# Six target chunks of 9 and 11 blocks instead of seven of 6, 10 and 8, in a graph-attention kernel

## The edit

The chunks are 9 and five times 11 blocks, where they were 6, five times 10, and 8; so 12 passes do what 14 did. Masks and flat masks take their places from one pool of six (it was a ring of six for masks and one of two for flat masks); a split group takes two places of it. The groups that are split are set by lists: 6 in pass 1, 9 in even and 11 in odd passes, where it was 8 in each pass from pass 2 on. Which compares VectorE takes is set anew. At a turn the sums are copied in the middle of a group, at a group that the pass decides, and only the last group of a pass is done block by block (it was the last two). The products for the values lie in other tiles, the second half's values are made four groups earlier, and the loads at the start have another order. The last chunk is finished in three parts.

```diff
-    MB = 10
+    MB = 11
     MC = MB * P
-    FIRST = 6
+    FIRST = 9
     BLOCKS = [FIRST] + [MB] * ((NT - FIRST) // MB)
-    BLOCKS.append(NT - sum(BLOCKS))
...
-    RING = 6
+    SLOTS = 6
...
-    EARLY = RING
+    EARLY = 4
...
-                   [(a // G + 14, 1, a, a + 8) for a in range(0, NT, 8)])
+                   [(a // G + 10, 1, a, a + 8) for a in range(0, NT, 8)])
...
-    SIDES = [slice(0, BANKS // 2), slice(BANKS // 2, BANKS)]
-
-    RZ = 2
+    SIDES = [slice(0, BANKS // 2), slice(BANKS // 2, BANKS), slice(BANKS, BLOCKS[-1])]
+    SPLIT_FIRST = (9, 12, 15, 18, 22, 26)
+    SPLIT_EVEN = (5, 8, 10, 13, 16, 18, 21, 24, 27)
+    SPLIT_ODD = (5, 7, 9, 12, 14, 16, 18, 21, 23, 25, 27)
     def split(k, g):
-        return k >= 2 and g % 4 == 1
+        if k < 2:
+            return k == 1 and g in SPLIT_FIRST
+        return g in (SPLIT_ODD if k % 2 else SPLIT_EVEN)
+    taker = []
+    taken = []
+    for i in range(NG * NPS):
+        taken.append(len(taker))
+        taker += [i] * (2 if split(i // NG, i % NG) else 1)
+    def place(i):
+        return taken[i] % SLOTS
+    def flat_place(i):
+        return (taken[i] + 1) % SLOTS
+    def groups_out(n):
+        return taker[n - SLOTS] + 1 if n >= SLOTS else 0
...
+    def turn_group(k):
+        return {1: 1, 2: 2}.get(k, 4)
+    def last_groups(k):
+        return 2 if k == LAST else 1
     def dve_share(k, g):
         if k == 0:
-            return 2 if g < EARLY else 1
-        if g % 2 or g == 4:
-            return 2 if k % 2 and g == 21 or k == 1 and g % 8 == 5 else 1
-        return 1 if k % 2 == 0 and g == 16 else 2
+            return 2 if g < EARLY or g % 8 == 6 else 1
+        if split(k, g):
+            return 1
+        if k == 1:
+            return 1 if g in (1, 2, 4, 6, 10, 13, 19, 24, 29) else 2
+        return 1 if g in ((4, 6, 10, 19, 29) if k % 2 else (4, 6, 9, 12, 14, 19, 22, 25, 30)) else 2
...
-            load_xt(0)
+            for k, att in enumerate((att_src, att_dst)):
+                sp.dma_start(att_col[:, k:k + 1], att.rearrange("a h f -> (h f) a")).then_inc(att_loaded, 16)
+            sp.dma_start(w_nat, weight).then_inc(params_loaded, 16)
             sp.dma_start(w_ext[:, 0:F], weightT).then_inc(params_loaded, 16)
-            for b in range(1, NXB):
+            for b in range(NXB):
                 load_xt(b)
...
             def compare(k, g):
                 i = NG * k + g
...
-                if i >= RING:
-                    act.wait_ge(slot_free, i - RING + 1)
+                if groups_out(taken[i]):
+                    act.wait_ge(slot_free, groups_out(taken[i]))
                 d = scores_row(k)
-                for h, t in compares(k, g)[1]:
+                for m, (h, t) in enumerate(compares(k, g)[1]):
+                    if k and g == turn_group(k) and m == 1:
+                        copy_all_lows(k - 1)
...
             def xor_adj(i):
...
                 dve.wait_ge(masks_ready, i + 1)
-                nc.vector.tensor_tensor(flat16[:, splits_before(i) % RZ, :, :, 0:m16],
-                                        masks16[:, i % RING, :, :, 0:m16], group_adj(i),
+                dve.wait_ge(slot_free, groups_out(taken[i] + 1))
+                nc.vector.tensor_tensor(masks16[:, flat_place(i), :, :, 0:m16],
+                                        masks16[:, place(i), :, :, 0:m16], group_adj(i),
                                         ALU.bitwise_xor).then_inc(flat_ready, 1)
...
-                if g == 3:
+                if g == turn_group(k + 1):
                     for n in range(len(pairs(k))):
                         add_halves(k, n).then_inc(bank_free, 1)
```

More of the change, by code:

```diff
@@ L39, in gat_kernel @@
     BANKS = 8
-    assert H == 2 * HP and BLOCKS[-1] == BANKS
+    assert H == 2 * HP and sum(BLOCKS) == NT
     W = FO + 1
@@ L100, in pairs_before @@
         return sum(len(pairs(i)) for i in range(k))
-    SIDES = [slice(0, BANKS // 2), slice(BANKS // 2, BANKS)]
-    RZ = 2
+    SIDES = [slice(0, BANKS // 2), slice(BANKS // 2, BANKS), slice(BANKS, BLOCKS[-1])]
+    SPLIT_FIRST = (9, 12, 15, 18, 22, 26)
+    SPLIT_EVEN = (5, 8, 10, 13, 16, 18, 21, 24, 27)
+    SPLIT_ODD = (5, 7, 9, 12, 14, 16, 18, 21, 23, 25, 27)
     def split(k, g):
-        return k >= 2 and g % 4 == 1
+        if k < 2:
[12 more added lines that the diff above has]
+        return taker[n - SLOTS] + 1 if n >= SLOTS else 0
     def splits_before(i):
-        return sum(split(n // NG, n % NG) for n in range(i))
+        return (taken[i] if i < len(taken) else len(taker)) - i
     def part_of(s, n):
         return next(r for r in range(NP) if PARTS[r][1] == s and PARTS[r][2] <= n < PARTS[r][3])
+    def turn_group(k):
+        return {1: 1, 2: 2}.get(k, 4)
+    def last_groups(k):
+        return 2 if k == LAST else 1
     def dve_share(k, g):
         if k == 0:
-            return 2 if g < EARLY else 1
-        if g % 2 or g == 4:
-            return 2 if k % 2 and g == 21 or k == 1 and g % 8 == 5 else 1
-        return 1 if k % 2 == 0 and g == 16 else 2
+            return 2 if g < EARLY or g % 8 == 6 else 1
[4 more added lines that the diff above has]
+        return 1 if g in ((4, 6, 10, 19, 29) if k % 2 else (4, 6, 9, 12, 14, 19, 22, 25, 30)) else 2
     with ExitStack() as ctx:
@@ L145, in gat_kernel @@
         xt_sb = vals_raw[:, 0:N]
[L146 to L153, removed]
+        feat_first = vals_raw[:, NT * (HP * VT // 2 - HP * FO):].rearrange("p (t f) -> p t f", t=NT)
+        masks_raw = sb("masks_raw", [P, SLOTS * HP * G * MC // 4], F32)
+        masks = masks_raw[:].bitcast(FP8).rearrange("p (r h t m) -> p r h t m", r=SLOTS, h=HP, t=G)
+        masks16 = masks_raw[:].bitcast(U16).rearrange("p (r h t m) -> p r h t m", r=SLOTS, h=HP, t=G)
         adj_raw = sb("adj8", [P, NT, MC // 4], F32)
@@ L157, in gat_kernel @@
         adj16 = adj_raw[:].rearrange("p t m -> p (t m)").bitcast(U16).rearrange("p (t m) -> p t m", t=NT)
-        feat = adj_raw[:, :, FIRST * P // 4:FIRST * P // 4 + F]
+        feat_other = adj_raw[:, :, FIRST * P // 4:FIRST * P // 4 + HP * FO]
         drow_raw = sb("drow", [P, 2, HP * MC], F32)
@@ L163, in gat_kernel, with prods @@
         x_res = sb("x_res", [P, MB, F], F32)
+        def prods(r):
+            home = stage_raw[:] if r % 2 and r < NP - 1 else x_res[:].rearrange("p j f -> p (j f)")
+            return home[:, 0:2 * PX].rearrange("p (k x w) -> p k x w", k=2, w=W)
         s_neg = sb("s_neg", [P, NT, H], F32)
@@ L169, in gat_kernel @@
         flat_w = sb("flat_w", [P, NT, H], F32)
-        pq_exp = sb("pq_exp", [P, 2, NT, H], F32)
+        pq_exp = drow_raw[:, 0, HP * FIRST * P:].rearrange("p (k t h) -> p k t h", k=2, h=H)
         den_inv = sb("den_inv", [P, MB, HP, 1], F32)
@@ L183, in gat_kernel @@
         max_diag = sb("max_diag", [H, H], F32)
-        ones = sb("ones", [H, P], F32)
-        bias_b = sb("bias_b", [P, F], F32)
         setup = drow_raw[:, 1]
@@ L205, in gat_kernel @@
         flat_arg = piece(NT * H).rearrange("p (t h) -> p t h", h=H)
+        ones = piece(P)
+        bias_b = piece(F)
         assert cursor[0] <= HP * MC
@@ L333, in _ @@
             load_scores(1)
-            load_x(0)
             for r in range(2, NP):
@@ L341, in _ @@
                 sp.wait_ge(vals_stored, 16 * (r - 1))
+            load_x(0)
             for k in range(NPS):
@@ L371, in _ @@
             nc.gpsimd.memset(half[:], -0.5).then_inc(half_set, 1)
-            nc.gpsimd.memset(ones[:], 1.0).then_inc(ones_set, 1)
+            nc.gpsimd.memset(ones, 1.0).then_inc(ones_set, 1)
             def load_adj(c, u):
@@ L417, in high_parts, with copy_all_lows @@
                 nc.scalar.activation(
-                    vals_b[:, xs, :, 0:W].rearrange("p x k w -> p k x w"), prods[:, r % 2, :, 0:(b - a) * HP],
+                    vals_b[:, xs, :, 0:W].rearrange("p x k w -> p k x w"), prods(r)[:, :, 0:(b - a) * HP],
                     ACT.Copy, scale=1.0 / LO).then_inc(highs_ready, 1)
+            def copy_all_lows(k):
+                if k:
+                    act.wait_ge(y_ready, k)
+                else:
+                    act.wait_ge(lows_ready, 2 * (NP - 2))
+                for n in range(len(pairs(k))):
+                    copy_lows(k, n)
             def compare(k, g):
@@ L424, in compare @@
                     act.wait_ge(drow_loaded[k % 2], 16 * (k // 2 + 1))
-                if i >= RING:
-                    act.wait_ge(slot_free, i - RING + 1)
+                if groups_out(taken[i]):
+                    act.wait_ge(slot_free, groups_out(taken[i]))
                 d = scores_row(k)
-                for h, t in compares(k, g)[1]:
+                for m, (h, t) in enumerate(compares(k, g)[1]):
+                    if k and g == turn_group(k) and m == 1:
+                        copy_all_lows(k - 1)
                     n = g * G + t
                     hh = half_of(k) * HP + h
```

(73 more changed lines are left out.)

## The computation

```python
h_prime = (x @ weight.T).reshape(n, heads, f_out)
alpha_src = jnp.sum(h_prime * att_src, axis=-1)
alpha_dst = jnp.sum(h_prime * att_dst, axis=-1)
C = alpha_src[None, :, :] + alpha_dst[:, None, :]
tau = adj.T[..., None] * jnp.exp(jnp.maximum(0.2 * C, C))
z = jnp.einsum('mnh,nhf->mhf', tau / jnp.sum(tau, axis=1, keepdims=True), h_prime)
x = layernorm(x + z + bias)
```

## Baseline

| | |
|---|---|
| time, median of 3 | 1433.34 us (1432.49 to 1436.15) |
| the profiled execution's own time | 1428.15 us |
| its span | 1426.3 us |
| TensorE busy | 1360.8 us (95%) |
| VectorE busy | 1362.0 us (95%) |
| ScalarE busy | 1365.1 us (96%) |
| GpSimd busy | 137.3 us (10%) |
| chain that ended last | TensorE 53%, ScalarE 42%, VectorE 2% |
| granted TensorE clock, mean | 0.99 |

### Profiler output for the unedited kernel

How to read it: one execution, slowest core, us unless ns; L and a number is a source line. 1 busy time by engine, 2 the same in 40 slices (tenths; PEclk the granted TensorE clock), 3 DMA queues, 4 the chain that set the end, 5 groups by cost and what they waited for, 6 DMA issues and landing times.

```text
span 1426.3 us, 59092 instructions
## 1 busy us (share of the span) xinstructions
PE 1360.8 (95%) x27550; PEld 1353.4 (95%) x27550; DVE 1362.0 (95%) x1700; ACT 1365.1 (96%) x1240; POOL 137.3 (10%) x136
## 2 busy tenths in 40 slices
PE   6877999999999999999999999999999999999996
PEld 5777989999999999999999999999999999999996
DVE  5999989989999999989999999999999999899997
ACT  3899999999999999999999999999999999999994
POOL 1100110100101100002000002000101001002000
PEclk9899999999999999999999999999999999999998
DMA  8993999538889358899268899278887275794200
GB/s 187 180 201 121 166 135 151 93 87 117 74 108 135 86 136 80 69 127 127 79 136 70 92 109 133 71 136 74 102 118 103 71 136 52 87 136 94 81 3 17
DMA packets 91069, 152.50 MB, mean 107 GB/s; under 512 B 3772, under 2 KB 78152, under 8 KB 90824
## 3 DMA queue, kind: packets, MB, share of 16 engines
q0 software_dynamic: 59136, 67.12, 53.1%
q1 hardware_dynamic: 30944, 80.68, 16.2%
q10 hardware_dynamic: 744, 0.93, 0.2%
HBM read 332.73 MB, written 17.31 MB: 245 GB/s over the span
## 4 chain that ended last, share of the span: by engine, by line
PE 53%; ACT 42%; DVE 2%; issue 1%; DMA 1%; POOLq 0%; ACTq 0%; DVEq 0%; POOL 0%
ACT masks_raw L431 40%; PE psum L852 34%; PE psum L856 12%; PE psum L861 7%; ACT vals L417 1%; DMA drow<-in_L_gnn_weight_dram 1%; DVE masks_raw L515 0%; DVE masks_raw L641 0%; DMA drow<-first_dst_scores_dram 0%; PE psum L821 0%; DVE stage L663 0%; ACT stage L439 0%; DVE flat L599 0%; DVE bn L694 0%; DVE vals L611 0%
## 5 line engine op out<-in xcount | busy, mean ns | idle before, releaser
L852 PE MATMUL psum<-vals,masks_raw 128*128 128x132 f16 (+1 forms) x16384 | 1336.5, 213 | 44.1 <-DVE masks_raw L641 26.8
L431 ACT ACTIVATE masks_raw<-drow,s_steep 128x1280 fp8e4<-128x1280 f32 (+2 forms) x1139 | 1325.5, 1260 | 22.0 <-DMA drow<-first_dst_scores_dram 18.7
L852 PEld LDWEIGHTS psum<-vals,masks_raw 128*128 128x128 fp8e4 x16384 | 1182.1, 96 | 49.0 <-issue 27.0
L856 PE MATMUL psum<-vals,adj 128*128 128x132 f16 x5376 | 960.4, 221 | 0.4 <-issue 0.4
L641 DVE TENSOR_TENSOR masks_raw<-masks_raw,adj 128x2560 uint16<-128x2560 uint16 (+2 forms) x448 | 612.2, 1367 | 13.9 <-issue 13.7
L515 DVE TENSOR_SCALAR masks_raw<-drow,s_neg 128x1280 fp8e4<-128x1280 f32 (+2 forms) x653 | 521.5, 824 | 9.4 <-PE psum L861 7.6
L856 PEld LDWEIGHTS psum<-vals,adj 128*128 128x128 fp8e4 x5376 | 517.7, 96 | 0.5 <-issue 0.4
L861 PE MATMUL psum<-vals,flat 128*128 128x66 f16 x3712 | 234.4, 192 | 1.0 <-issue 1.0
L861 PEld LDWEIGHTS psum<-vals,flat 128*128 128x128 fp8e4 x3712 | 225.1, 96 | 1.2 <-issue 1.1
L376 POOL DMA_DIRECT2D adj<-in_adj_dram x112 | 93.3, 836 | 1156.8 <-PE psum L861 896.7
L861 PE MATMUL psum<-vals,adj 128*128 128x66 f16 x1920 | 190.2, 192 | 0.0
(11 more groups left out here) (63 smaller groups left out, 141.7 us busy)
## 6 DMA issues: line engine op xcount, KB each, us to landing
adj<-in_adj_dram POOLq DMA_DIRECT2D x80, 640.0 KB, 10.8
vals<-vals_dram SPq DMA_DIRECT2D x48, 792.0 KB, 5.0
drow<-dst_scores_dram SPq DMA_DIRECT2D x10, 1280.0 KB, 11.4
vals_dram<-vals SPq DMA_DIRECT2D x16, 792.0 KB, 7.0
adj<-in_adj_dram POOLq DMA_DIRECT2D x16, 512.0 KB, 8.6
adj<-in_adj_dram POOLq DMA_DIRECT2D x16, 384.0 KB, 24.6
vals<-in_xT_dram SPq DMA_DIRECT2D x8, 512.0 KB, 9.3
x_res<-in_x_dram SPq DMA_DIRECT2D x5, 640.0 KB, 6.8
```

The source lines that it names most:

```text
L431: last = nc.scalar.activation(masks[:, i % RING, h, t, 0:width(k)], d[:, h], ACT.Sigmoid, scale=STEEP, bias=s_steep[:, n, hh:hh + 1], satu ...
L852: nc.tensor.matmul(psum[:, bank, o:o + w], masks[:, i % RING, h, t, js], vals[:, n, h, 0:w], start=n == 0 and o == 0, stop=False, skip_gro ...
L856: return nc.tensor.matmul(o, adj8[:, n, js], vals[:, n, :, VA:VT], start=False, stop=n == NT - 1, skip_group_check=True)
```

## Measured

Run time went up by 4.8%.

The changed kernel takes 1504.22 us (median of 4, 1501.05 to 1505.97) where the kernel before takes 1434.69 us on the same chip: a ratio of 1.0478, 95% interval 1.0455 to 1.0501. It is 4.8% slower, about 70 us, where 12 us of gain were forecast.

A forecast was written before the change was run, and what follows sets the result against it. VectorE was to bound the steady passes at 113.9 us of work, about 115 us a pass. Gains and costs of 10 + 2 + 2 - 2 = 12 us off 1433 gave 1421 us, range 1404 to 1437.

The forecast's parts named there:

- VectorE becomes the bound at 113.9 us of work a pass: Steady passes of eleven blocks: compares, ANDs, XORs and finishing give VectorE 113.9 us, against ScalarE's 111.5; ten passes gain 0 to 3 us.
- VectorE would be idle for 1% of a pass: Steady passes: with 1% idle beside VectorE's 113.9 us of work, a pass takes about 115 us, 10.45 a block.
- the relief that was forecast: Steady passes: TensorE gets relief while VectorE becomes the bound; no size was given.
- turns free banks sooner: Turns between passes: freeing banks sooner, together with weights loaded ahead of the inputs, may give 1 to 3 us.
- the other side would be the pool of six places: Mask pool: six places hold some 4.5 groups, VectorE waits 2 us more a pass, 1441 us; slower had chance 0.15.
- the first two passes gain 10 us: Start: ScalarE's 167 compares take 1.151 us each, 52 us more for six block-passes, 8.7 each; about 10 us gained.
- weights loaded ahead of the inputs give 1 to 3 us: Start: loading weights ahead of the inputs, together with turns that free banks sooner, may give 1 to 3 us.
- a tail in three parts costs about 2 us: End of the kernel: finishing in three parts costs about 2 us.
- let ScalarE off with 111.5 us: Steady passes: 103.0 us plus 8.5 for 81 wider compares gives ScalarE 111.5 us a pass, or 10.15 a block.

## Afterwards

### Why the prediction was wrong

**The main cause of the measured outcome is a jam at each turn from one pass to the next.** The change moved VectorE's adds of the sums in PSUM from group 3 to group 4 of the new pass, in all but the first two turns, and cut the places for masks from six with two more for flat masks to six for both. TensorE may not start the pass before the adds. It stood 5.0 us at the turn that was read closely, and 45.4 us in all at nine turns, where the kernel before stood 13.1; meanwhile the six places filled, and VectorE and ScalarE each stood 9.8 us in the 29.6 us from that turn on. With the adds alone moved two groups earlier the kernel took 1450.52 us where the changed kernel takes 1504.22; with ScalarE's copies and the adds both at group 2 it took 1446.64 us. With eight places and the adds left late it took 1446.42 us; that run leaves out some of the adjacency to make room, and with the same left out and six places it took 1500.64. Adds and places are two halves of one cause: late adds make TensorE stand, and few places hand that stand on to the other two engines, which have little to spare. One thing stays open: the change also cut the work that TensorE does block by block at the end of a pass from two groups to one, and no run has that put back or has the adds at group 3, so what each brought to the stand is not shown.

**That VectorE becomes the bound at 113.9 us of work a pass: the work was right, the step from work to time failed.** VectorE's busy time was 113.9 us a pass, and the two sizes behind it came out at 1.613 us for an AND and 1.612 for an XOR, as worked out. But the pass took 123.05 us and not 115. The step that failed is that VectorE would be idle for 1% of a pass: no row stood behind it (in the steady passes before it was busy 200.57 of 207 us, so idle for 3%), and it put the wait at the changed turn at nothing. The order of VectorE's work around the turn had to be laid beside TensorE's end of the pass: at the turn that was read, four ANDs and seven compares of the new pass stand between the last AND of the old pass and the adds. TensorE had ended the pass 9.4 us after the old pass's last AND began, and the adds came 13.7 us after it. TensorE did get the relief that was forecast, but little of it: with copies and adds at group 2 it was busy 222.85 us for the 22 blocks of two passes, 10.1 a block, where it was 10.3 before.

**That turns free banks sooner: this had the wrong sign.** A bank is free when ScalarE has copied its low sums and VectorE has added the high ones. The copies came in time (ScalarE did not wait at them at the turn that was read); the adds, which come last, did not, and TensorE's standing for them grew from 13.1 to 45.4 us.

**That the other side would be the pool of six places, at 2 us a pass and 1441 us: the mechanism was named, but as the less likely case and at about a fifth of its size.** Over ten passes VectorE stood some 9 us a pass for places (87.4 in all) and ScalarE 10 (100.2). It was also not the pool alone: with six places kept and only the adds moved, some 53 of the 70 us were gone.

**That the first two passes gain 10 us: the compares were right, the gain a little high.** ScalarE's 167 compares took 193.1 us, 1.156 each where 1.151 was worked out. VectorE's last AND of the second pass started at 247.28 us where it started at 191.46 before, 55.8 us later where 52 were forecast: 9.3 us for each of the six added block-passes (one block in one pass), which at 10.48 leaves some 7 us of gain. The steady passes lost it many times over.

**That weights loaded ahead of the inputs give 1 to 3 us: they gave nothing.** The chain of waits at the start of the changed kernel (start, length, what):

```profile
2.59 4.06 DMA vals<-in_xT_dram
6.78 3.96 PE psum L873 x32
11.87 3.88 DMA first_dst_scores_dram<-drow
15.77 7.03 DMA drow<-first_dst_scores_dram
```

The first projections start at 6.78 us where they started at 11.32, but the store of the first scores took 3.88 us where it took 1.30, and their load 7.03 where it took 5.03, so that both kernels have the scores at 22.8 us. The load is of nine blocks, 1152 KB, where it was 768 KB for six; why the store took longer was not tried.

**That a tail in three parts costs about 2 us: it came out near that.** From the start of TensorE's last product to the end of the span it is 14.5 us where it was 11.2. The last chunk is also of 11 blocks where it was of 8, so the 3.3 us are not those of the third part alone.

**What stays when the jam is gone.** With eight places and both copies and adds at group 2 the kernel took 1443.26 us, still 0.57% (0.35 to 0.79%) above the kernel before. A pass then takes 116.9 us, 10.63 a block, against 10.48 a block before. By its trace ScalarE sets the pass, and not VectorE, with its compares, 2.3 us of copies, and a wait of 4 to 4.5 us for the last sums; in the steady passes before, it waited some 0.9 us a pass there (7.4 us between 385 and 1213 us). The forecast had let ScalarE off with 111.5 us, which was right for its work, and no wait at its copies; a pass of 116.9 and not 115 is 19 of the 22 us over the forecast. Whether later copies, with eight places and the adds at group 2, would win that wait back was not tried. Fewer XORs were no way out: with eight split groups a pass, VectorE's waits for places grew from 87.4 to 105.0 us and the kernel took 1495.36 us.

The Trainium skill's page "Perfetto Trace Analysis", section "Optimization Strategy", says that the same gap returning on an engine that ought to be full can mean too few buffers. This trace agrees by half: two more places gave back 56 us, but an earlier place in the order for seven adds gave back 53 us with no more room.

### What to carry to other kernels

Where three engines are all full, price a change by the order around the points at which one waits for another, not only by busy time: find the instruction that frees the accumulators and count what stands before it in its own engine's queue. A wait for a free buffer can be an echo: look at what the engine that should empty the buffers was waiting for just before. When a remedy makes such waits vanish, add up all waits of that engine, as some may only have moved (here ScalarE's from the places to the copies). Two remedies that each give back most of the loss (56 and 53 of 70 us), and together little more (60), act on the same jam.

### What the runs showed of the hardware

After TensorE had stood for 5.0 us its granted clock was 0.54 over the next 3.4 us and then 1.00 again; a step of three products that took 0.17 us took 0.33 in that stretch. By an estimate from these rows (3.4 us at 0.54 of the clock), that cost some 1.6 us more at this turn, beside the 5.0 of the stand. The Trainium skill's page "TensorE: Matmul & The Clock Gate", section "Part 1: The HAM clock gate (the "warmup" mystery)", says that the array runs at 1.2 GHz when it has been idle; the row agrees.
